# A 128-row software pipeline: GpSimd's products and vector transfers re-planned, the second trace summed by a transfer, two input vectors, a loop of 12 rows

**Profiler page.** One profiled execution on the slowest core, in us unless ns is written; L12 is line 12 of the kernel. 1 busy time (PEld: TensorE's weight loads), 2 busy tenths in 40 slices (PEclk: granted clock), 3 DMA queues, 4 the chain that ended last, 5 costly groups with the idle time before them and its releaser, 6 DMA issues. The chain is left out here.

```text
span 7934.0 us, 115894 instructions
## 1 busy us (share of the span) xinstructions
PE 6368.9 (80%) x32270; PEld 4520.6 (57%) x32270; DVE 7147.9 (90%) x14695; ACT 5860.9 (74%) x12025; POOL 2282.6 (29%) x1541
## 2 busy tenths in 40 slices
PE   6777777777777777777777777777777769999998
PEld 4555555555555555555555555555555548888887
DVE  8999999999999999999999999999999966666665
ACT  7777877777777777777777787777777845555554
POOL 2333333333333333333333333333333310000000
PEclk9999999999999999999999999999999989999999
DMA  5666666666666666666666666666666648888887
GB/s 113 141 136 137 140 140 140 137 139 140 139 138 138 138 135 139 137 138 140 140 140 138 136 140 136 137 135 139 140 140 140 140 98 192 202 202 202 202 201 162
DMA packets 1048570, 1162.63 MB, mean 147 GB/s; under 512 B 84560, under 2 KB 900688, under 8 KB 1015376
## 3 DMA queue, kind: packets, MB, share of 16 engines
q0 software_dynamic: 147456, 604.05, 39.0%
q1 hardware_dynamic: 900688, 554.81, 26.3%
HBM read 284.13 MB, written 270.53 MB: 70 GB/s over the span
## 5 line engine op out<-in xcount | busy, mean ns | idle before, releaser
L282 PE MATMUL ps_add<-prod_a,ident 128*128 128x512 f32 x2048 | 1214.2, 677 | 784.1 <-DVE inp_vec L707 311.2
L282 PE MATMUL ps_add<-prod_b,ident 128*128 128x512 f32 x2048 | 1172.7, 657 | 0.0
L282 PEld LDWEIGHTS ps_add<-prod_a,ident 128*128 128x128 f32 x2048 | 358.7, 207 | 1008.8 <-issue 475.9
L1202 ACT ACTIVATE y_t<-ps_z,vec 128x256 f32<-128x256 f32 x1056 | 499.3, 473 | 456.9 <-PE ps_z L1136 456.9
L1279 DVE TENSOR_TENSOR out_half<-x_block,ps_out 128x512 f32<-128x512 f32 x512 | 351.3, 687 | 485.2 <-PE ps_out L1104 476.9
L282 PEld LDWEIGHTS ps_add<-prod_b,ident 128*128 128x128 f32 x2048 | 429.8, 210 | 566.0 <-issue 566.0
L1108 PE MATMUL ps_z<-ln_t,ws_t 128*128 128x256 f32 x2112 | 628.0, 379 | 1.4 <-ACT ln_t L1181 1.4
L1136 PE MATMUL ps_z<-y_t,v_t 128*128 128x256 f32 x2104 | 627.5, 380 | 0.0
L818 DVE TENSOR_TENSOR inp_vec<-inp_vec,trace 128x1024 f32<-128x1024 f32 x128 | 598.1, 4673 | 0.8 <-ACT trace L621 0.8
L1266 DVE TENSOR_SCALAR ln_block<-x_block,norm 128x128 f32<-128x128 f32 x2112 | 578.2, 343 | 14.6 <-DMA x_block<-x_dram 13.3
L541 ACT ACTIVATE coef<-ps_turn 128x192 f32<-128x192 f32 x128 | 42.3, 330 | 732.9 <-PE ps_turn L384 732.9
(11 more groups left out here) (232 smaller groups left out, 18972.7 us busy)
## 6 DMA issues: line engine op xcount, KB each, us to landing
x_block<-x_dram SPq DMA_DIRECT2D x264, 512.0 KB, 5.9
x_row<-in_x_dram SPq DMA_DIRECT2D x256, 512.0 KB, 5.3
soft<-soft_relu POOLq DMA_DIRECT2D x128, 1024.0 KB, 9.9
x_row<-prod_a POOLq DMA_DIRECT2D x256, 512.0 KB, 6.0
x_row<-inp_vec POOLq DMA_DIRECT2D x256, 512.0 KB, 4.8
x_dram<-x_row SPq DMA_DIRECT2D x128, 1024.0 KB, 6.1
out_dram<-out_half SPq DMA_DIRECT2D x1024, 128.0 KB, 3.1
forget_sum<-forget POOLq DMA_DIRECT2D x128, 512.0 KB, 4.6
```

The costliest lines, as they stand in the source:

```text
L282: last = nc.tensor.matmul(psA[bank][:, :, :], ident[:, :], four(t, g), start=t is terms[0], stop=t is terms[-1])
L1202: nc.scalar.activation(Y[slot % 2][:, chunks(g), t, :], psZ[g][t % 2][:, 0:HALF].rearrange("p (j b) -> p j b", b=NB), ACT.Sigmoid, bias=ve ...
```

**Timings so far.**

| | before |
|---|---|
| median of 3 runs | 7928.97 us (7922.53 to 7932.85) |
| profiled execution | 7936.09 us, span 7934.0 us |
| VectorE (DVE) busy | 7147.9 us, 90% |
| TensorE (PE) busy | 6368.9 us, 80% |
| ScalarE (ACT) busy | 5860.9 us, 74% |
| GpSimd (POOL) busy | 2282.6 us, 29% |

**Computes.**

```python
# x: (16, 128, 128, 128); b = batch 16, rows 128, w 128, channels 2*c = 128
n = _ln_c(x)                                   # layer norm over the channels
forget = sigmoid(n @ Wf + bf + 2.0); in_gate = sigmoid(n @ Wi + bi)
delta  = softplus(n @ Wd + bd) * 0.1
A_f, B_f = fft2(padded 7x7 taps)               # complex coefficient per pixel row, column, channel
mag = sqrt(Ar**2 + Ai**2 + 1e-8)
Ar, Ai = Ar, Ai times 0.95 * sigmoid(mag) / (mag + 1e-8)
inp_r = delta_r * in_gate_r * (Br * n_r - Bi * n_i)
inp_i = delta_i * in_gate_i * (Br * n_i + Bi * n_r)
def step(h):                                   # 16 steps from zero
    return (fg_r * (Ar * h_r - Ai * h_i) + inp_r, fg_i * (Ar * h_i + Ai * h_r) + inp_i)
x = x + [h_r, h_i]
t = tokens(x)
x = t + ffn(_ln_t(t))    # x @ W.T, batch norm, then a scan of sigmoid(wx_t + y @ V.T) over 2048 steps
```

**Change tried.**

- `trace2 = trace1^2 + 2 det1` was a VectorE operation on ScalarE's square. Now ScalarE squares with a scale of sqrt(1/2), and a GpSimd-issued transfer adds `det1`, so that the tile holds half of trace 2; its readers take it with factors of 2 or 1/2.
- `inp_vec` becomes two tiles, one for even and one for odd rows, so that `inp_vec` of a row is built one pass of the loop earlier on VectorE.
- The depths (which row's piece is done in which pass) and the order on all engines are new. The VectorE statistics of the row's result move from r-4 to r-3, most products of the recurrence from r-3 to r-2. On GpSimd the order is new around its products.
- The loop runs over 12 rows at a time: 12 rows unrolled, 9 turns of 12 rows, and the rest unrolled.

```diff
-            VV = sb("inp_vec", [P, NB, C])
+            VVS = [sb(f"inp_vec{i}", [P, NB, C]) for i in range(2)]
...
             def rows(eng, row):
-                for r in range(2 * 4):
-                    row(r, r % 4)
-                with eng.Fori(2, ROWS // 4) as i:
-                    for m in range(4):
-                        row(4 * i + m, m)
-                for r in range(ROWS // 4 * 4, ROWS + LAST_DEPTH):
-                    row(r, r % 4)
+                for r in range(1 * 12):
+                    row(r, r % 12)
+                with eng.Fori(1, ROWS // 12) as i:
+                    for m in range(12):
+                        row(12 * i + m, m)
+                for r in range(ROWS // 12 * 12, ROWS + LAST_DEPTH):
+                    row(r, r % 12)
...
+                    if on(r - 1):
+                        nc.gpsimd.dma_start(FSUM[:, :, :], FGS[(m - 1) % 2][:, 1, :, :], accum_op=ALU.add).then_inc(forget_summed, 16)
...
                     if on(r - 2):
                         pool.wait_ge(matrix_part, 2 * (r - 2) + 1)
                         pool.sem_inc(pool_step, 1)
+                        nc.gpsimd.dma_start(halves(X[(m - 2) % 4], 1), halves(PAS[(m - 2) % 2], 1), accum_op=ALU.add).then_inc(matrix_added1, 16)
+                        pool.wait_ge(matrix_part, 2 * (r - 2) + 2)
+                        pool.sem_inc(pool_step, 1)
                         nc.gpsimd.dma_start(halves(X[(m - 2) % 4], 0), halves(PAS[(m - 2) % 2], 0), accum_op=ALU.add).then_inc(matrix_added0, 16)
                     if on(r - 1):
-                        pool.wait_ge(coef_step_2, 2 * (r - 1) + 2)
+                        pool.wait_ge(coef_step_1, 4 * (r - 1) + 4)
                         pool.wait_ge(forget_summed, 16 * r)
                         TT(TR1[:, :, :], FSUM[:, :, :], coef[(m - 1) % 2][:, 0, :].unsqueeze(1).broadcast_to([P, NB, H]), ALU.mult).then_inc(trace1_ready, 1)
-                    if on(r - 2):
-                        pool.wait_ge(matrix_part, 2 * (r - 2) + 2)
-                        pool.sem_inc(pool_step, 1)
-                        nc.gpsimd.dma_start(halves(X[(m - 2) % 4], 1), halves(PAS[(m - 2) % 2], 1), accum_op=ALU.add).then_inc(matrix_added1, 16)
-                    if on(r - 1):
                         pool.wait_ge(forget_prod_ready, r)
                         TT(DT1[:, :, :], FPROD[:, :, :], coef[(m - 1) % 2][:, 3, :].unsqueeze(1).broadcast_to([P, NB, H]), ALU.mult).then_inc(det1_ready, 1)
+                        pool.wait_ge(det1_ready, r)
+                        pool.sem_inc(pool_step, 1)
+                        pool.wait_ge(trace1_sq, r)
+                        pool.sem_inc(pool_step, 1)
+                        nc.gpsimd.dma_start(TR2[:, :, :], DT1[:, :, :], accum_op=ALU.add).then_inc(trace2_added, 16)
...
                     if on(r):
-                        pool.wait_ge(gate_read_1, 10 * r + 4)
-                        pool.sem_inc(pool_step, 1)
-                        nc.gpsimd.dma_start(FSUM[:, :, :], FGS[m % 2][:, 1, :, :], accum_op=ALU.add).then_inc(forget_summed, 16)
...
+                        pool.wait_ge(gate_read_1, 10 * r + 7)
                         TT(FPROD[:, :, :], FGS[m % 2][:, 0, :, :], FGS[m % 2][:, 1, :, :], ALU.mult).then_inc(forget_prod_ready, 1)
...
-                        nc.scalar.activation(TR2[:, :, :], TR1[:, :, :], ACT.Square).then_inc(trace1_sq, 1)
+                        nc.scalar.activation(TR2[:, :, :], TR1[:, :, :], ACT.Square, scale=ROOT_HALF).then_inc(trace1_sq, 1)
...
-                        act.wait_ge(trace2_ready, r - 1)
-                        nc.scalar.activation(TR4[:, :, :], TR2[:, :, :], ACT.Square).then_inc(trace2_sq, 1)
...
+                        act.wait_ge(trace2_added, 16 * (r - 1))
+                        nc.scalar.activation(HS2[:, :, :], TR2[:, :, :], ACT.Square, scale=2.0, bias=0.5).then_inc(trace2_half_sq, 1)
...
+                        nc.scalar.activation(TR4[:, :, :], TR2[:, :, :], ACT.Square, scale=2.0).then_inc(trace2_sq, 1)
...
                     if on(r - 3):
                         TT(full(PAS[(m - 3) % 2], 1), full(PAS[(m - 3) % 2], 1), both(HS2, 1), M).then_inc(matrix_part, 1)
                         TT(full(PAS[(m - 3) % 2], 0), full(PAS[(m - 3) % 2], 0), both(HS2, 0), M).then_inc(matrix_part, 1)
+                    if on(r - 2):
+                        v.wait_ge(soft_added, 16 * (r - 1))
+                        STT(full(IG, 0), full(SP, 0), 0.1, full(IG, 0), M, M).then_inc(gain, 1)
+                        v.wait_ge(bx_sums_1, 2 * (r - 2) + 1)
+                        v.wait_ge(gain, 2 * (r - 2) + 1)
+                        TT(four(VVS[(m - 2) % 2], 0), psA[0][:, :, :], four(IG, 0), M).then_inc(inp_ready, 1)
+                        v.wait_ge(bx_sums_1, 2 * (r - 2) + 2)
+                        TT(four(VVS[(m - 2) % 2], 1), psA[1][:, :, :], four(IG, 1), M).then_inc(inp_ready, 1)
                     if on(r):
                         v.wait_ge(x_loaded, 32 * (r + 1))
...
-                    if on(r - 3):
-                        v.wait_ge(scalar_coef1, r - 2)
-                        TT(full(VV, 1), full(VV, 1), both(AC, 1), M)
+                    if on(r - 2):
+                        v.wait_ge(inp_ready, 4 * (r - 2) + 2)
+                        TT(full(PAS[(m - 2) % 2], 0), full(VVS[(m - 2) % 2], 0), cf2(coef[(m - 2) % 2], 0, True), M)
+                    if on(r - 3):
+                        v.wait_ge(scalar_coef, 2 * (r - 3) + 1)
+                        TT(full(VVS[(m - 3) % 2], 1), full(VVS[(m - 3) % 2], 1), both(AC, 1), M).then_inc(scalar_part, 1)
...
-                    if on(r - 2):
-                        v.wait_ge(det1_ready, r - 1)
-                        v.wait_ge(trace1_sq, r - 1)
-                        STT(TR2[:, :, :], DT1[:, :, :], 2.0, TR2[:, :, :], M, A).then_inc(trace2_ready, 1)
```

More of the change, by code:

```diff
@@ L293, in row @@
                     if on(r - 2):
+                        bank_free(ADD_READERS, 2, 0, r)
+                        pe.wait_ge(b_cross, 2 * (r - 2) + 2)
+                        add_up(0, 3, PAS[(m - 2) % 2], PBuf).then_inc(bx_sums_2, 1)
+                    if on(r - 1):
+                        bank_free(TURN_READERS, 1, 0, r)
+                        for b in range(4):
+                            last = nc.tensor.transpose(psT[:, b, :], XN[:, 4 + b, :], ident[:, :])
+                        last.then_inc(xn_turned_1, 1)
+                    if on(r - 2):
+                        bank_free(ADD_READERS, 2, 1, r)
+                        add_up(1, 2, PAS[(m - 2) % 2], PBuf).then_inc(bx_sums_2, 1)
+                    if on(r - 1):
+                        bank_free(TURN_READERS, 1, 1, r)
+                        for b in range(4):
+                            last = nc.tensor.transpose(psT[:, b, :], XN[:, 8 + b, :], ident[:, :])
+                        last
                         bank_free(GATE_READERS, 4, 0, r)
@@ L305, in row @@
-                    if on(r - 1):
-                        bank_free(TURN_READERS, 1, 0, r)
-                        pe.wait_ge(xn, 2 * (r - 1) + 1)
-                        for b in range(4):
[L309 to L326, removed]
@@ L335, in row @@
+                        pe.wait_ge(xnt_ready, 4 * (r - 1) + 2)
+                        for b in range(4):
+                            last = nc.tensor.matmul(psG[:, 1, b * C:(b + 1) * C], XNT[:, 4 + b, :], wg[:, 0 * C:1 * C], start=True, stop=True)
+                        last.then_inc(gate_sums_1, 1)
                         bank_free(TURN_READERS, 1, 2, r)
@@ L370, in row @@
                         for b in range(4):
-                            last = nc.tensor.matmul(psG[:, 3, b * C:(b + 1) * C], XNT[:, 8 + b, :], wg[:, 2 * C:3 * C], start=True, stop=True)
+                            last = nc.tensor.matmul(psG[:, 3, b * C:(b + 1) * C], XNT[:, 4 + b, :], wg[:, 1 * C:2 * C], start=True, stop=True)
                         last.then_inc(gate_sums_1, 1)
+                    if on(r - 2):
+                        bank_free(ADD_READERS, 2, 3, r)
+                        add_up(1, 1, PAS[(m - 2) % 2], PBuf).then_inc(ah_sums, 1)
+                    if on(r - 4):
+                        pe.wait_ge(lnx_ready, 2 * (r - 4) + 1)
+                        for b in range(0 * HB, 1 * HB):
+                            last = nc.tensor.matmul(psM[:, 0:C + 1], LNX[:, b, 0:C], LNX[:, b, 0:C + 1], start=False,
+                                                    stop=fixed((r - 4)) and (r - 4) == ROWS - 1 and b == NB - 1 and 0 == 1)
+                        last.then_inc(gram_added, 1)
+                    if on(r - 2):
+                        bank_free(ADD_READERS, 2, 4, r)
+                        pe.wait_ge(a_straight, r - 1)
+                        add_up(0, 3, PAS[(m - 2) % 2], PBuf).then_inc(ah_sums, 1)
+                    if on(r - 4):
+                        pe.wait_ge(lnx_ready, 2 * (r - 4) + 2)
+                        for b in range(1 * HB, 2 * HB):
```

(140 more changed lines are left out.)

477 lines of the change are left out of this document (187 added, 290 removed).

**Outcome.** The edit saved 7.5% of the run time.

The changed kernel takes 7335.53 us (median of 3 runs, 7334.97 to 7335.97) against 7928.97: ratio 0.9253, 95% interval 0.9232 to 0.9274, or 593 us less. The forecast was 7,575 us, which is 354 us less than before and 240 us above what was measured. Its direction held; its range ended at 7,440 us and did not reach down to the measured time.

What follows compares the result with a forecast made beforehand. VectorE was taken to bound the row part. Gains of 180 us (product stall), 145 us (trace 2) and 80 us (loop) sum to 405 us, less about 50 us for new gaps: 7,575 us, between 7,440 and 7,790 us.

Steps and rivals of the forecast that it cites:

- this term: VectorE's inp_vec product with the scalar coefficient, 4.75 us beside GpSimd's two products against 1.22: net 1.4 us a row, 180 us.
- 1.1 us of stall that should remain: Beside GpSimd's two adjacent products in the new order: about 1.1 us a row of VectorE stall still left.
- 1 us allowed for GpSimd's third product: In the row part: 1 us a row taken off the gain for GpSimd's third product falling less well.
- 5.4 us of harmless VectorE work: Beside GpSimd's two products: one in_gate product, two products that read PSUM and 16 statistics instructions, some 5.4 us.
- Adding trace 2 by a transfer: In each row: the trace-2 operation leaves VectorE for a transfer, 128 x 1.135 = 145 us won.
- The longer loop: At loop turns: 9 instead of 30, 21 x 4.9 = 103 us at most, of which 80 counted.
- new gaps from tighter dependencies: In the row part: dependencies closing within one pass open small gaps, 0.3 to 0.5 us a row, about 50 us.
- The way to a slower kernel: Tighter depths make VectorE wait each row for ScalarE or TensorE, say 4.5 us: about 8,050 us; chance of slower 0.10.

**Why the prediction had the direction and missed the size.**

- The main cause of the 593 us is which VectorE instructions run while GpSimd multiplies. Before, a VectorE product on two SBUF tiles started inside GpSimd's two adjacent products, waited for the end of both and took 4.79 us on average instead of about 1.22; after, the operation in that place takes 1.76 us. That is 3.03 us a row, 128 x 3.03 = 388 us. With nothing but VectorE's 16 statistics instructions moved away from beside the two products, the changed kernel took 7938.4 us, all of the gain gone: 3.0 us a row of it came from this product and 1.4 us from a second one that now met GpSimd's third product. With GpSimd's second product cut to a sixteenth and nothing else changed in the loop, the kernel before took 7614.33 us against 7933.84, and the operation 1.57 us. In all these kernels the operation ends 1.08 to 1.10 us after the GpSimd product that it waited for.
- The Trainium skill (page "SBUF — State Buffer", section "SBUF: two separate sides") says that VectorE and GpSimd share one pair of SBUF ports as an exclusive lock: a VectorE operation with two SBUF inputs and a GpSimd operation that reads SBUF block each other for the whole instruction. The traces agree: 4.79 against 1.22 us for two SBUF inputs, the end always 1.09 us behind GpSimd's, a GpSimd product of 2.36 us that becomes up to 3.3 us when it starts inside such a VectorE operation, and no lengthening of statistics (one input, 0.85 us for four) or of products with a PSUM operand (0.68 us).
- The step that failed is the size of this term. The forecast named it and counted 1.4 us a row, 180 us: 3.5 us won, less 1.1 us of stall that should remain, less 1 us allowed for GpSimd's third product. Measured were 3.03 us a row, 388 us; these 208 us are most of the 240 us by which the forecast was off. In place of the 1.1 us, 0.54 us remained, and in place of the 1 us the third product cost VectorE next to nothing.
- The 1.1 us has no working. The forecast put 5.4 us of harmless VectorE work beside the pair of products; the pair took 5.89 us before (3007.45 to 3013.34), which would leave 0.5 us. That this is close to the measured 0.54 us is luck. One of the instructions counted, the product for `in_gate`, ended as the pair began (3036.49), so only 4.41 us of cover stood beside it; and the pair itself took 4.99 us (3036.49 to 3041.48), in an order in which no transfer is issued between its two products. With the pair as long as before, 1.5 us of stall would have remained by this count.
- The allowance had no row behind it. In the changed kernel the third product begins inside or behind one VectorE operation on two SBUF tiles. Where it begins inside, it is GpSimd that waits, which costs nothing on the path, and the rest of the product runs beside statistics.
- That the third product can cost something is shown too: with the statistics moved, it fell beside an operation on two SBUF tiles, which took 2.66 us on average. So the allowance was for something real, which the new plan avoids.
- Adding trace 2 by a transfer instead of on VectorE was sized right: forecast 145 us for 128 operations of 1.135 us, and with the operation back on VectorE the kernel was 137 us slower (7472.27 us).
- The longer loop was forecast at 80 us, from 4.9 us for each of 21 turns saved. In the kernel before it is worth 69 us (7867.38 against 7936.22 us), 3.2 us a turn in the row part: the 4.9 us divided all of VectorE's idle time by the turns, though its largest listed wait, 7.2 us in 11 times for a small square on ScalarE, does not come with them. In the changed kernel, putting the loop of 4 rows back cost 135 us (7470.78 us), 7.7 us a turn, less what the shorter end gave back. So the 80 us fell between a lower value in the old plan and a higher one in the new plan by luck. The changed kernel still pays 22 us behind the last arithmetic.
- The forecast took off 50 us for new gaps from tighter dependencies. There were next to none: beside the loop turns the listed waits of VectorE come to 1.5 us in 22 rows. The way to a slower kernel, waits of 4.5 us a row for ScalarE or TensorE, did not open, with ScalarE busy 885 and TensorE 810 of 1000 us. Its price of about 8,050 us was not worked out in full: 4.5 us of waits a row against the 3.5 us won, with the other two terms of the forecast kept, give about 7,830 us, which is not slower than before.
- The row adds up: 49.02 - 44.64 = 4.38 us, of which 3.03 are the stall, 1.135 the trace-2 operation and the remaining 0.2 not assigned. Over 127 distances this is 556 us; the row part lost 614.1 us, the other 58 in loop turns and the uneven rows around them. The three parts that were undone one at a time (603, 137 and 135 us) add up to more than 593 us: with the statistics moved, a third GpSimd product costs time that it cost in neither kernel, and a loop turn costs more in the denser plan.
- What stays open: the new depths and the second input vector were not undone alone. They move work between passes and remove no VectorE instruction; with the statistics moved away, the whole plan brought nothing visible, but what the depths are worth with the right neighbours is not known. It is also not settled why, in the kernel before, the VectorE product did not get in between GpSimd's two products (3010.13 to 3010.36 in the records, which are rough on GpSimd). With the second product cut to a sixteenth it did: it ended 1.09 us after the first product, while the second was still in the record.

**What to carry to other kernels.**

Where VectorE is the bound and GpSimd computes beside it, look for a VectorE instruction whose mean is far above that of its twins of the same shape (here 4.79 against 1.22 us), and see what GpSimd does in that moment. Here 388 us were lost in an engine that showed as 90% busy, beside a GpSimd that was busy 29% of the time, and no list of waits showed them. Put VectorE work with one SBUF operand or with a PSUM operand next to GpSimd's products and keep products on two SBUF tiles away, before changing anything else. Moving one block can lose the whole gain again. Make a loop turn cheap by doing it seldom, above all in a plan without slack.

**What the runs showed of the hardware that was not expected.**

A turn of a hardware loop costs several microseconds at these program sizes: 7.7 us a turn in the dense plan, of which VectorE shows 6.1 us as issue on average (30.5 us in five turns with the loop of 4 rows), and 3.2 us in the looser one (66.6 us for 21 turns). The page "Runtime: NRT & Kernel Launch" of the Trainium skill, section "Instruction fetch mechanics", says that a taken branch to code outside a small window of prefetched instructions forces a fetch before the engine can go on. That gaps stand at the turns agrees with it, but no run here isolates the fetch.

The time between the last arithmetic and the end of the span was 44 us in the changed kernel (7289.4 to 7333.7) and 22 us in the kernel before (7911.6 to 7934.0). It was 45 us with trace 2 on VectorE and 44 us with the statistics moved, both with the new plan and the loop of 12; about 23 us with the loop of 4 put back, and about 24 us in the kernel before with the loop of 12. The transfers of instructions in that stretch, after and then before:

```profile
q14 instruction: 21, 0.17, 1.3%
```

```profile
q14 instruction: 6, 0.05, 1.0%
```

So the longer tail comes with the new plan's 12-row program and not with a loop of 12 as such; 15 more instruction transfers stand in it (30 more in the kernel with trace 2 on VectorE, at the same length). What they fetch was not tried.
